# Gate 0 and up 0 of a group interleaved over pairs of x tiles, with the gathers, adapter loads and roundings reordered

**Profile.** How to read it: one execution, slowest core, us unless ns; L and a number is a source line. 1 busy time by engine, 2 the same in 40 slices (tenths; PEclk the granted TensorE clock), 3 DMA queues, 4 the chain that set the end, 5 groups by cost and what they waited for, 6 DMA issues and landing times.

```text
span 1789.9 us, 28558 instructions
## 1 busy us (share of the span) xinstructions
PE 1762.0 (98%) x8424; PEld 1479.6 (83%) x8424; DVE 1495.5 (84%) x2940; ACT 645.9 (36%) x811; POOL 156.0 (9%) x292
## 2 busy tenths in 40 slices
PE   7899999999999999999999999999999999999999
PEld 5688888888888888888888888888888888888887
DVE  5798987987899888987998888987999888896553
ACT  4433334224433334224433343224333343222221
POOL 5000000110000000010000001011000001000000
PEclk9899999999999999999999999999999999999999
DMA  7655544554655544554555545455554445445553
GB/s 213 194 170 179 170 136 130 171 173 131 189 181 172 159 143 145 166 166 147 185 172 170 162 130 168 154 167 144 159 155 142 144 130 176 151 144 192 187 188 101
DMA packets 161520, 288.87 MB, mean 161 GB/s; under 512 B 17938, under 2 KB 99490, under 8 KB 161074
## 3 DMA queue, kind: packets, MB, share of 16 engines
q1 hardware_dynamic: 149010, 256.96, 44.6%
q0 software_dynamic: 12448, 31.33, 7.3%
HBM read 266.91 MB, written 44.11 MB: 174 GB/s over the span
## 4 chain that ended last, share of the span: by engine, by line
PE 92%; DVE 3%; DMA 2%; issue 1%; SPq 1%; ACT 1%; ACTq 0%; DVEq 0%
PE out_ps L1056 12%; PE out_ps L1058 12%; PE out_ps L1057 12%; PE gate_ps L1056 8%; PE gate_ps L1058 8%; PE gate_ps L1057 8%; PE up_ps L1056 8%; PE up_ps L1058 8%; PE up_ps L1057 8%; PE t_ps L1169 2%; PE gate_ps L1086 2%; PE up_ps L1086 2%; PE out_ps L1086 1%; DVE w_lo L730 1%; DVE room L845 1%
## 5 line engine op out<-in xcount | busy, mean ns | idle before, releaser
L549 ACT ACTIVATE w_hi<-w_raw 128x1024 fp32r<-128x1024 f32 x320 | 350.0, 1094 | 837.1 <-PE up_ps L1058 255.2
L732 DVE TENSOR_TENSOR w_lo<-w_raw,w_hi 128x1024 fp32r<-128x1024 f32 x308 | 383.9, 1246 | 143.7 <-ACT w_hi L549 140.4
L845 DVE COPY_PREDICATED room<-q_mask,code_ps 128x256 f32<-128x256 uint8 (+1 forms) x840 | 363.2, 482 | 2.9
L1056 PE MATMUL gate_ps<-x_hi,w_hi 128*128 128x512 f32 (+1 forms) x712 | 282.7, 397 | 9.0 <-DVE x_lo L739 8.9
L1058 PE MATMUL gate_ps<-x_hi,w_lo 128*128 128x512 f32 (+1 forms) x712 | 279.3, 392 | 0.0
L1057 PE MATMUL gate_ps<-x_lo,w_hi 128*128 128x512 f32 (+1 forms) x712 | 279.0, 392 | 0.0
L839 DVE TENSOR_SCALAR q_mask<-room,thr 128x256 uint8<-128x256 f32 (+1 forms) x840 | 273.7, 367 | 0.7
L1056 PE MATMUL out_ps<-act_hi,w_hi 128*128 128x512 f32 x672 | 263.5, 392 | 0.0
L1056 PE MATMUL up_ps<-x_hi,w_hi 128*128 128x512 f32 x672 | 262.5, 391 | 0.2 <-DVE w_lo L732 0.2
L1058 PE MATMUL up_ps<-x_hi,w_lo 128*128 128x512 f32 x672 | 262.2, 390 | 0.0
L1057 PE MATMUL up_ps<-x_lo,w_hi 128*128 128x512 f32 x672 | 262.0, 390 | 0.0
(11 more groups left out here) (137 smaller groups left out, 2087.0 us busy)
## 6 DMA issues: line engine op xcount, KB each, us to landing
w_raw<-w_in SPq DMA_DIRECT2D x268, 512.0 KB, 3.7
b_raw<-bgu_gathered SPq DMA_DIRECT2D x261, 128.0 KB, 2.5
w_raw<-weff_scratch SPq DMA_DIRECT2D x32, 512.0 KB, 4.2
bgu_gathered<-bgu_in SPq DMA_DIRECT2D x32, 352.0 KB
x_scratch<-x POOLq DMA_DIRECT2D x32, 256.0 KB, 3.9
out<-x SPq DMA_DIRECT2D x31, 256.0 KB, 2.3
ad_gathered<-ad_in SPq DMA_DIRECT2D x32, 192.0 KB
w_raw<-ad_gathered SPq DMA_DIRECT2D x12, 512.0 KB, 3.4
```

Source lines behind the costliest of these rows:

```text
L549: return nc.scalar.activation(dst, src, ACT.Copy)
L732: done = nc.vector.tensor_tensor(by_tile(w_lo, c % SLOTS), raw_by_tile(c, last), f32(by_tile(w_hi, c % SLOTS)), ALU.subtract)
L845: add(lambda: nc.vector.copy_predicated(target, q_mask[:, 2 * (i % 3) + chain, 0:width], code_of.to_broadcast([P, width])), after=0, befor ...
L1056: mm(out_ap, w_hi_ap, m_hi, start=start, stop=False)
```

**Starting point.**

| what | value |
| --- | --- |
| median of 3 runs | 1794.77 us (1792.7 to 1795.53) |
| the profiled execution's own time | 1791.54 us |
| its span in the profile | 1789.9 us |
| PE busy | 1762.0 us, 98% of the span |
| DVE busy | 1495.5 us, 84% |
| ACT busy | 645.9 us, 36% |
| PE waiting for `b_stack` of DVE, whole span | 11.4 us in 5 waits, the longest 8.1 us |
| PE waiting for the first `x_lo` | 8.9 us |
| codebook steps on DVE, L845 and L839 | 363.2 us and 273.7 us |
| mean granted clock | 0.996 |

**Reference program.**

```python
# x: (32, 64, 1024) f32; each of the 32 sequences picks one of 16 LoRA adapters
def lora_add(base, inp, A, B):
    Ab, Bb = A[layer_idx][lora_indices], B[layer_idx][lora_indices]
    t = jnp.einsum('bri,bni->bnr', Ab, inp)
    return base + jnp.einsum('bor,bnr->bno', Bb, t) * 0.5
gate = lora_add(jnp.einsum('bnh,fh->bnf', x, W_gate), x, A_gate, B_gate)   # F = 2752
up   = lora_add(jnp.einsum('bnh,fh->bnf', x, W_up), x, A_up, B_up)
act  = jax.nn.silu(gate) * up
x    = x + lora_add(jnp.einsum('bnf,hf->bnh', act, W_down), act, A_down, B_down)
# second layer: weight + lora_delta, divided by exp(scale_log), put on the nearest
# of 32 codebook levels, scaled back, plus lora_delta -> w_eff (1024 x 1024)
x    = x + x @ w_eff.T
```

**Change tried.**

1. In every group TensorE computes gate 0 and up 0 together: two tiles of x for gate 0, the same two for up 0, and so on; both units are marked done only at the end.
2. At the start, unit 1 is loaded behind the first part of x, both A units are issued ahead of the B tiles, the gather of B is split into tiles 1 to 3 and the rest, and unit 6 is loaded ahead of the second part of the gather. The codebook set-up is placed later.
3. SyncE's loop now loads units 7 to 38, not 6 to 37, and a B tile is loaded ahead of an even unit instead of an odd one. B tile 1 and unit 6 of a group are loaded ahead of the loop.
4. ScalarE places the adapters' `t` ahead of rounding unit 5; ScalarE rounds and VectorE splits the next B tile ahead of silu and product.

```diff
 # SyncE, at the start
-            load_unit(U_UP0, None, w_in[1, :, :])
+                if part.start == 0:
+                    load_unit(U_UP0, None, w_in[1, :, :])
...
             load_a_first(0)
+            load_a_first(1)
             for b in range(BG):
...
-            load_a_first(1)
             load_unit(4, 0, w_in[4 - U_P, :, :])
...
             for b in range(BG):
-                if b == BG // 2:
-                    load_unit(5, 0, w_in[5 - U_P, :, :])
-                gather_b(0, b // 4, b % 4, first[b])
+                gather_b(0, b // 4, b % 4, first[b], slice(1, EARLY), b_early_gathered)
+            load_unit(5, 0, w_in[5 - U_P, :, :])
...
+            wait(b_early_gathered, 16 * BG)
+            load_b(1, b_source(0, 1), 2 * P)
+            load_unit(6, 0, w_in[6 - U_P, :, :])
+            for b in range(BG):
+                gather_b(0, b // 4, b % 4, first[b], slice(EARLY, FT))
...
 # SyncE, in a group
-                    if 7 <= c <= 5 + 2 * NT and c % 2 == 1:
-                        q = (c - 5) // 2
+                    if 40 <= c <= 4 + 2 * NT and c % 2 == 0:
+                        q = (c - 4) // 2
                         load_b(g * LN_B + q, b_source(g, q), 2 * P)
...
-                wait(b_gathered, (g + 1) * (16 * BG))
                 with loop(sp, 2) as i:
                     for k in range(16):
...
                         if k % 2 == 1:
-                            q = i * 8 + (k + 1) // 2
+                            q = i * 8 + (k + 3) // 2
+                            if k == 1:
+                                wait(b_gathered, (g + 1) * (16 * BG))
                             load_b(g * LN_B + q,
                                    bgu_g[bass.ds(g, 1), bass.ds(q, 1), :, :, :].rearrange("a t r c n -> (a t r) c n"), 2 * P)
-                        load_unit(6 + k, half + i * 8,
-                                  w_in[bass.ds(i * 16 + (6 + k - U_P), 1), :, :].rearrange("a p n -> (a p) n"))
+                        load_unit(7 + k, half + i * 8,
+                                  w_in[bass.ds(i * 16 + (7 + k - U_P), 1), :, :].rearrange("a p n -> (a p) n"))
...
-                for c in range(38, U_FFN):
+                for c in range(39, U_FFN):
...
                     unit(U_FFN + 5)
+                    load_b((g + 1) * LN_B + 1, b_source(g + 1, 1), 2 * P)
+                    unit(U_FFN + 6)
...
 # ScalarE
-                round_unit(4, half)
                 round_b(g * LN_B, 2 * P)
-                done(U_UP0)
-                round_unit(5, half)
+                round_unit(4, half)
                 done(U_A + 1)
                 place_t(2 * g, P, 2, gu_dst)
+                round_unit(5, half)
                 round_unit(6, half)
...
                             paired(q)
+                            round_b(g * LN_B + q + 1, 2 * P)
                             silu_pair(g * FT + q, 1 + k // 2)
-                            round_b(g * LN_B + q + 1, 2 * P)
...
 # VectorE
+                            split_b(g * LN_B + q + 1, 2 * P)
                             product(g * FT + q, 1 + k // 2)
-                            split_b(g * LN_B + q + 1, 2 * P)
...
 # TensorE, the start of a group
-                unit(U_G0 % SLOTS, gate_ps[0][:, :], x_moving,
-                     wait=lambda k: pe.wait_ge(x_split, g * KT + (k + 1))).then_inc(unit_done, 1)
-
-                up(base, U_UP0, 0)
+                for kk in range(0, KT, 2):
+                    for c, out_ap in ((U_G0, gate_ps[0]), (U_UP0, up_ps[0])):
+                        pe.wait_ge(w_split, base + c + 1)
+                        for k in range(kk, kk + 2):
+                            pe.wait_ge(x_split, g * KT + (k + 1))
+                            cols = slice(k * P, (k + 1) * P)
+                            last = three(out_ap[:, :], w_hi[:, c % SLOTS, cols], w_lo[:, c % SLOTS, cols],
+                                         x_hi[:, k, :], x_lo[:, k, :], k == 0)
+                        if kk == KT - 2:
+                            last.then_inc(unit_done, 1)
```

More of the change, by code:

```diff
@@ L29 @@
 HALF_TG = TG // 2
+EARLY = 4
 UNIT = KT * P
@@ L158, in build @@
         x_loaded = [sem("x_loaded0"), sem("x_loaded1")]
-        b_first_loaded = sem("b_first_loaded")
+        b_first_loaded, b_early_gathered = sem("b_first_loaded"), sem("b_early_gathered")
         b_loaded, q_loaded, q_ab_loaded = sem("b_loaded"), sem("q_loaded"), sem("q_ab_loaded")
@@ L252, in gather_a, with gather_b @@
                              agu_in[one, :, :, :].rearrange("a p m n -> (a p) m n")).then_inc(a_gathered, 16)
-            def gather_b(g, s, b, one):
+            def gather_b(g, s, b, one, part=slice(0, FT), gathered=b_gathered):
                 rows, pair = slice(b % 2 * RANK, b % 2 * RANK + RANK), bass.ds(s * 2 + b // 2, 1)
-                sp.dma_start(bgu_g[bass.ds(g, 1), :, rows, pair, :].rearrange("a t k c n -> (a t) (k c) n"),
-                             bgu_in[one, :, :, :].rearrange("a t k n -> (a t) k n")).then_inc(b_gathered, 16)
+                sp.dma_start(bgu_g[bass.ds(g, 1), part, rows, pair, :].rearrange("a t k c n -> (a t) (k c) n"),
+                             bgu_in[one, part, :, :].rearrange("a t k n -> (a t) k n")).then_inc(gathered, 16)
             def gather_d(g, s, b, one):
@@ L608, in _ @@
                     copy(x_hi[:, j, :], x_staged[:, j, :]).then_inc(x_rounded, 1)
[L609 to L612, removed]
+                if part.start == 0:
+                    act.wait_ge(w_loaded[1], 16)
+                    copy(w_hi[:, U_UP0, :], w_raw[:, U_UP0, :]).then_inc(w_rounded, 1)
+            round_unit(U_A, 0)
             round_ab(0, PIECES[0][1], q_b_first)
+            round_unit(U_A + 1, 0)
             def ffn(g, last):
@@ L624, in ffn @@
                 done(U_G0)
+                round_b(g * LN_B, 2 * P)
                 round_unit(4, half)
-                round_b(g * LN_B, 2 * P)
-                done(U_UP0)
-                round_unit(5, half)
                 done(U_A + 1)
                 place_t(2 * g, P, 2, gu_dst)
+                round_unit(5, half)
                 round_unit(6, half)
@@ L787, in _ @@
                 split_x(j, j, slice(j, j + 1), staged=True)
[L788 to L792, removed]
+                if j + 1 == FIRST_PARTS[0].stop:
+                    split_unit(U_UP0, U_UP0)
+            dve.wait_ge(code_loaded, 16)
+            codebook(range(0, 14))
             split_unit(U_A, U_A)
-            codebook(range(9, len(chain)))
             split_unit(U_A + 1, U_A + 1)
-            dve.wait_ge(unit_done, U_G0 + 1)
-            split_unit(4, 4)
+            codebook(range(14, len(chain)))
             split_ab(0, PIECES[0][1], q_b_first)
-            split_b(0, 2 * P)
             dve.wait_ge(exp_step, EXP_STEPS)
@@ L954, in _ @@
             dve.wait_ge(q_ab_split, 2)
+            dve.wait_ge(unit_done, U_UP0 + 1)
+            split_b(0, 2 * P)
+            split_unit(4, 4)
             def ffn(g, last):
@@ L1016, in ffn @@
                     done(U_FFN + U_G0)
+                    split_b((g + 1) * LN_B, 2 * P)
                     split_unit(4, base + U_FFN + 4)
-                    split_b((g + 1) * LN_B, 2 * P)
             def second(g, last):
@@ L1116, in ffn @@
                 base = g * U_FFN
-                pe.wait_ge(w_split, base + U_G0 + 1)
                 pe.wait_ge(prod_done, g * FT + 1)
-                unit(U_G0 % SLOTS, gate_ps[0][:, :], x_moving,
-                     wait=lambda k: pe.wait_ge(x_split, g * KT + (k + 1))).then_inc(unit_done, 1)
-                up(base, U_UP0, 0)
+                for kk in range(0, KT, 2):
[8 more added lines that the diff above has]
+                            last.then_inc(unit_done, 1)
                 for s in range(2):
```

**Effect.** Change in run time: +11.6%.

The kernel after the change took 2002.62 us (median of 4 runs, 2002.0 to 2004.3) against 1793.74 us before on the same chip: a ratio of 1.1164, 95% interval 1.1151 to 1.1177. The profiled execution after has a span of 2000.4 us against 1789.9 us, 210.5 us more.

The account below looks back on a forecast made before the run. The prediction took TensorE, busy for 98% of the span, to bound the kernel before, and a ring of waits to decide the loop after: 1795 + 92 + 6 - 3 - 3 - 7 = 1880 us, range 1825 to 1915 us.

Parts of the forecast that it names:

- a ring of waits in the loop: Looped pairs: B split, B loads, even unit's load, rounding and splits wait on each other, 13.0 us a pair against 11.82.
- the slack in it: Looped pairs: some 7 us in all taken off the forecast time for slack in the ring.
- the start: Kernel start: gives back 3 us, about 2.5 for A and the wait on t, 1 for the first units.
- The sum is 13.0 us against 11.82: Looped pairs: the ring's terms exceed TensorE's pair time, adding 1.15 us for each of 20 pairs in 4 groups, 92 us.
- even unit's issue to its rounding: Ring in the loop: the even unit lands 3.7 us after its issue.
- even split to the next B split: Ring in the loop: codebook steps of 2.8 us until the odd split, then 1.15 us to the B split; 5.10 us.
- earlier B splits: B splits, with product now coming later: they return perhaps 3 us.
- lands hardly earlier: Kernel start: the unit behind the long gather gains hardly any time; no size given.
- The start of the later groups: First pair of three groups: unit 5 rounded behind the placing of t adds about 2 us a group, 6 us.
- The other side: Loop: ring closes in under 11.82 us, TensorE never waits there, about 1789 us; chance 0.13 for faster by over 0.2%.

**Why the prediction was wrong.**

**What it said and what came.** It forecast 1880 us, slower by way of a ring of waits in the loop; the kernel took 2002.62 us against 1793.74 us before. The direction and the ring in the loop were right. Its length, the slack in it, the loads at a group's end and the sign of the start were not.

**The main cause, shown.** A B tile is now loaded ahead of an even unit of weights instead of an odd one, which gives the loop a ring with a mean turn of 13.80 us where TensorE needs 11.92 us for a pair. SyncE issues in order and must first wait until VectorE has split the B tile before, so the even unit is no longer fetched ahead and its load, rounding and split come into a ring with the B splits. With SyncE's order put back and all else of the change kept, the kernel took 1809.91 us; with that order alone put into the kernel before, it took 2020.27 us against 1793.63 us. The Trainium skill, page "DMA: Bandwidth & Descriptors", section "Anatomy of one DMA — SWDGE (gpsimd) path", says that the DMA engines do not wait on semaphores and that a wait is served by the issuing sequencer ahead of dispatch. The trace agrees for SyncE's queue: the B split ended at 620.50 us, the B loads were issued at 620.77 and the unit's load at 622.38, though the unit itself had no need to wait for it.

**The step that failed: "The sum is 13.0 us against 11.82, so 1.15 us more for each of 20 pairs in 4 groups, 92 us."** The ring was there, but its length was mis-sized. The sum was 12.97 us; the mean of 76 turns in the looped pairs is 13.80 us. These turns make up the pairs' whole 1048.8 us, 63 us more than 76 turns of 12.97 us. By terms, from the timelines of VectorE, SyncE's queue and ScalarE in the kernel after:

| part of the ring | forecast, us | mean of 76 turns, us |
| --- | --- | --- |
| B split to the B loads | 1.47 | 1.48 |
| B loads to the even unit's issue | 1.6 | 1.57 |
| even unit's issue to its rounding | 3.7 | 4.12 |
| rounding to the even split | 1.1 | 1.12 |
| even split to the next B split | 5.10 | 5.50 |

Two terms make the difference. The first is the landing. 3.7 us is the median over all weight loads before, and a ring takes the long ones in full. Already before, the loads that stood right behind a B tile took 3.99 us on average, 10 of 72 over 5 us; after it is 4.10 us on average, up to 7.01 us. The second is the way from the even split to the next B split. In 17 of 72 turns the odd split waited for its own unit, 12.2 us in all, since that unit is issued behind the even one and mostly behind two gathers; the forecast took only VectorE's own steps there. And in the last turn of each group this way took 6.90 us.

**The slack, taken off without a reason.** The forecast took 7 us off for slack in the ring. There was none: at the first and at the last of the 19 pairs of every group TensorE's `lora` matmul started 0.05 to 0.06 us behind the B split's end, and the ring set all the time between.

**The clock, which the forecast left out, cost nothing in the pairs.** TensorE was idle for 81.7 us of the added 143.0 us, and its matmuls were 61.3 us slower. One could think that each wait costs twice, once as idle time and once by the lower clock behind it. But after an idle time of 2.42 us the next pair took 15.10 us, at a mean granted clock of 0.77, and two pairs later TensorE again waited for the ring; the three pairs took 39.39 us, as three turns of the ring did (39.38 us). The slower matmuls ran in time in which TensorE would else have waited, and in the looped pairs the chain of work that ended last has no piece of TensorE's. No run holds the clock up, so this rests on the trace; a run bears it out. With the B split put ahead of the odd unit's split, the ring's turn fell by 1.26 us and the 76 pairs by 91.7 us (957.1 in place of 1048.8), with no further gain from the clock. The lower clock costs time where TensorE itself sets the pace: behind the wait at a group's end, the stretch up to the next group's first B tile took 158.2 to 158.7 us in place of 156.0. The Trainium skill, page "TensorE: Matmul & The Clock Gate", section "Part 1: The HAM clock gate", names two states, 1.2 GHz when idle and 2.4 GHz once busy. The traces agree as to the two levels: matmuls of 512 columns start 0.43 us apart after the wait of 2.42 us, and 0.23 us apart in the undisturbed pairs.

**A term that was missing: the end of a group.** The forecast looked at the loop and not at the loads behind it, where the same order holds. Both units taken ahead of the last B tile are loaded behind it, and only 5.5 us of matmuls cover that: a wait of 12.25 us in place of 0.85 us (9.10 us in the last group). Over four groups this part is 43.0 us longer; the forecast had one pair's 1.15 us for each. The forecast also counted a gain of about 3 us from earlier B splits. That gain exists in the ring: with SyncE's new order alone in the kernel before, where VectorE still multiplies gate and up (product) ahead of the B split, the time was 18 us longer than with the whole change. A group's last wait grew all the same.

**The start.** It was to give back 3 us and cost 3.9 us, the other sign. The A units did come earlier, and the wait of 2.46 us for the placed `t` was gone. But the second part of the gather is issued ahead of unit 7, and SyncE's queue in the kernel after shows what it costs (rows from the start of group 0):

```profile
24.22 7.44 SPq L257 DMA_DIRECT2D bgu_gathered<-bgu_in  x8
...
37.36 9.08 SPq L257 DMA_DIRECT2D bgu_gathered<-bgu_in  x8
50.60 0.38 SPq L224 DMA_DIRECT2D w_raw<-w_in  x1
```

Sixteen gathers stand there in place of eight, and the last eight alone keep the queue for 9.1 us. Unit 7 is issued at 50.60 us in place of 45.28, and the first looped pair ends its wait at 58.92 us in place of 55.06. The forecast said only that this unit lands hardly earlier.

**The start of the later groups.** The forecast put 6 us on three groups, since unit 5 is rounded behind the placing of `t`. With SyncE's order put back, the stretch from the last B tile to the first looped pair was 2.45, 2.7 and 4.65 us longer than before, 9.8 us in all, with waits for unit 5's split and for the first B tile in it. So the step held in kind and was too small. In the whole change the stretches are 16.2 us longer: 7.4 us by slower matmuls behind the wait at the group's end (158.71, 158.23 and 158.43 us in place of 156.0), and 8.8 us by longer waits up to the first looped pair.

**The other side** (the ring closes within 11.82 us and only the start counts, 1789 us) did not occur: the looped pairs had waits in all four groups.

**What stays open.** The 16 us left with SyncE's order put back were read from its trace (3.9 us at the start, 9.8 us at the three group starts, the rest at slower matmuls behind these and at the groups' ends), and not split by runs of their own. Why some loads of the even unit take up to 7 us to land was not looked into, nor was SyncE's pause of 2.6 us ahead of a group's last B tile. Which waits lower the clock was not settled either. After waits of 1.46, 1.95 and 2.39 us in the kernel after, the next pair had its full speed; after one of 1.72 us, it had not.

**What to carry to other kernels.**

When loads are issued by one engine in order, moving one that waits for a buffer also moves the wait onto every load behind it: write down the ring from that buffer's release back to itself, and compare it with the time of one turn of the loop, at the loop's end too. Put the mean of a load's time into the ring and not the median, and take nothing off for slack without a row that shows it: 0.83 us too little per turn was 63 us here. Once a ring sets the pace, do not add the busiest engine's lower clock on top: its slower matmuls (61.3 us here) fill time that it would have waited, and they count only where that engine sets the pace. The Trainium skill, page "Perfetto Trace Analysis", section "Optimization Strategy", says that one gap that comes back along a stretch can mean too few buffers; here a B tile had one buffer in the fast kernel and the slow one, and with the loads' order put back the gaps in the loop went away without a second.

**What the runs showed of the hardware.**

The granted clock also fell behind short idle times, in an engine that was otherwise busy all the time: the pair behind a wait of 1.23 us ran at a mean of 0.87. Of 76 looped pairs 24 ran partly at the lower level, and 25 with the gathers moved. Eight gathers for 3 tiles each were issued in 7.4 us and eight for 18 tiles each in 9.1 us. The eight undivided ones of the kernel before took 7.4 us (3.81 and 3.57), so splitting the gather in two more than doubled the time that it holds SyncE's queue.
